# Splitting the first routing unit of a mixture-of-experts layer in two, and moving two batches' sums to GpSimd

## What was changed

Unit 0 becomes two units of two tiles (pairs 0 and 1), so the head has five units. The order of the head's steps on the five engines is rearranged for it. The first list still covers eight tiles, now units 0 to 2. The weighted sums of batches 0 and 1, done by VectorE in slots 22 and 23, go to GpSimd behind the scatters of slots 19 and 20. Of VectorE's guest work, batch 1's apply moves from slot 25 to slot 26; batch 0's statistics for the attention norm stay in slot 25 and wait for batch 0 alone. VectorE's wait for the constants at its start is left out.

```diff
@@ -50,7 +50,7 @@
 X_BANK, H_BANK, G_BANK, Y_BANK = 0, 1, 2, 3
 SECOND_G = 5
 ONE_G = 32
-FIRST_UNIT = GROUPS
+FIRST_UNIT = GROUPS + 1
 UNITS = FIRST_UNIT + BATCH
 FRONT = GT - 1
 CONSTS_SET = 12
@@ -59,7 +59,7 @@
 SCHED_AT = tuple(sum(SCHED_STEPS[:k]) for k in range(4))
 GATE_STEPS = 5
 PLACES = 4
-POOL_SUMS = 2
+POOL_SUMS = 0
 
 CONSTS = dict(bg=EXPERTS, iota8=EXPERTS, iota=SLOTS, round=ORDERS[0], room=EXPERTS, step=ORDERS[1], prow=1,
               gamma=D, beta=D, eye=P, wg=EXPERTS, ones_at=1)
@@ -67,17 +67,23 @@
 
 def unit_tiles(u):
 
-    return (GT * u, GT) if u < FIRST_UNIT else (BT * (u - FIRST_UNIT), BT)
+    if u < 2:
+        return BT * u, BT
+    return (GT * (u - 1), GT) if u < FIRST_UNIT else (BT * (u - FIRST_UNIT), BT)
 
 
 def unit_pairs(u):
 
-    return (2 * u, 2 * u + 1) if u < FIRST_UNIT else (PAIRS + u - FIRST_UNIT,)
+    if u < 2:
+        return (u,)
+    return (2 * u - 2, 2 * u - 1) if u < FIRST_UNIT else (PAIRS + u - FIRST_UNIT,)
 
 
 def pair_unit(q):
 
-    return (q // 2, 2 * (q % 2)) if q < PAIRS else (FIRST_UNIT + q - PAIRS, 0)
+    if q < 2:
+        return q, 0
+    return (q // 2 + 1, 2 * (q % 2)) if q < PAIRS else (FIRST_UNIT + q - PAIRS, 0)
 
 
 def sum_before(u):
@@ -85,7 +91,9 @@
 
 
 def stats_before(u):
-    return GT * min(u, FIRST_UNIT) + BT * max(0, u - FIRST_UNIT)
+    if u < 2:
+        return BT * u
+    return GT * (min(u, FIRST_UNIT) - 1) + BT * max(0, u - FIRST_UNIT)
 
 
 def turn_place(u):
@@ -514,7 +522,7 @@
                         rows2[:, q % 3, t, :], None).then_inc(scattered[r], 16)
 
             def add_beta(phase, g):
-                gp.wait_ge(ln_done, g + 1 if phase == 0 else FIRST_UNIT + 2 * g + 2)
+                gp.wait_ge(ln_done, g + 2 if phase == 0 else FIRST_UNIT + 2 * g + 2)
                 gp.tensor_tensor(x_tok[:, tiles(g), :], x_tok[:, tiles(g), :],
                                  bet.unsqueeze(1).broadcast_to([P, GT, D]), ALU.add).then_inc(beta_added, 1)
 
@@ -525,7 +533,8 @@
 
             def weighted_sums(b):
                 got = y_got[:, b % 2, :, :, :]
-                gp.wait_ge(a_ln_done, b)
+                if b >= 2:
+                    gp.wait_ge(a_ln_done, b)
                 gp.wait_ge(y_loaded[b], 32)
                 gp.wait_ge(share_steps, 3)
                 at = 3 * (b - POOL_SUMS)
@@ -554,6 +563,10 @@
                     gp.wait_ge(halved, 2)
                 if 12 <= i < 12 + GROUPS:
                     add_beta(0, i - 12)
+                if i == 19:
+                    weighted_sums(0)
+                if i == 20:
+                    weighted_sums(1)
                 if 21 <= i < 23:
                     post_rstd_of(i - 21)
                 if i == 24:
@@ -629,15 +642,15 @@
             gp.wait_ge(consts_set, CONSTS_SET)
             pre_rstd(0)
             second_ids(0)
+            pre_rstd(1)
             second_ids(1)
-            pre_rstd(1)
             second_ids(2)
             pre_rstd(2)
-            scatter(0, 0)
+            scatter(0, 0, 1)
             pre_rstd(3)
-            scatter(0, 1)
             scatter(1, 0, 1)
             second_ids(3)
+            pre_rstd(4)
             scatter(2, 0, 1)
             second_ids(4)
             scatter(3, 0, 1)
@@ -679,7 +692,7 @@
 
                 first, many = unit_tiles(u)
                 bank, col = turn_place(u)
-                if u in (2, 3) or u == FIRST_UNIT + BATCH - 1:
+                if 2 <= u < FIRST_UNIT or u == FIRST_UNIT + BATCH - 1:
                     pe.wait_ge(xt_copied, u - 1 if u < FIRST_UNIT else u)
                 pe.wait_ge(ln_done, u + 1)
                 for t in range(many):
@@ -720,7 +733,7 @@
 
             def totals(k):
 
-                last = (1, 3, FIRST_UNIT + 4, UNITS - 1)[k]
+                last = (2, 4, FIRST_UNIT + 4, UNITS - 1)[k]
                 back = 2 if k == 3 else 1
                 bank, col = total_place(k)
                 pe.wait_ge(chosen_steps, 2 * last + 2)
@@ -755,28 +768,31 @@
                 pe.wait_ge(consts_set, CONSTS_SET)
                 rank(0)
                 fold_w(0)
+                rank(1)
                 fold_w(1)
-                pe.wait_ge(rank_steps, 1)
-                totals(0)
-                rank(1)
+                transpose_x(2)
                 rest_w(0)
-                transpose_x(2)
+                router(2)
                 rest_w(1)
                 fold_w(2)
-                router(2)
                 transpose_x(3)
                 fold_w(3)
+                pe.wait_ge(rank_steps, 3)
+                totals(0)
+                rank(2)
                 rest_w(2)
                 router(3)
                 rest_w(3)
+                transpose_x(4)
                 pe.wait_ge(sched, 1)
-                rank(2)
+                rank(3)
                 fold_w(4)
                 fold_w(5)
+                router(4)
                 rest_w(4)
-                pe.wait_ge(rank_steps, 5)
+                pe.wait_ge(rank_steps, 7)
                 totals(1)
-                rank(3)
+                rank(4)
                 rest_w(5)
                 fold_w(6)
                 fold_w(7)
@@ -1260,26 +1276,27 @@
             def head():
                 copy_x(0)
                 second_rows(0)
+                copy_x(1)
                 second_rows(1)
-                copy_x(1)
-                second_rows(2)
                 act.wait_ge(b_loaded, 48)
                 act.activation(b1_hi, b_raw[0:EXPERTS, 0:HID], ACT.Copy).then_inc(b1_steps, 1)
                 high_w2(0)
                 high_w1(0)
+                second_rows(2)
                 high_w2(1)
                 high_w1(1)
+                copy_x(2)
                 low_w1(0)
-                copy_x(2)
                 low_w1(1)
-                second_rows(3)
                 high_w1(2)
                 copy_x(3)
                 high_w1(3)
                 high_w2(2)
+                second_rows(3)
                 low_w1(2)
                 high_w2(3)
                 low_w1(3)
+                copy_x(4)
                 second_rows(4)
                 high_w1(4)
                 high_w2(4)
@@ -1525,7 +1542,7 @@
             def pre_stats(u):
                 first, many = unit_tiles(u)
                 if u < FIRST_UNIT:
-                    vec.wait_ge(x_loaded[u], 16)
+                    vec.wait_ge(x_loaded[max(0, u - 1)], 16)
                 for t in range(first, first + many):
                     vec.bn_stats(fstats[:, t, :], x_tok[:, t, :]).then_inc(stats_done, 1)
                 vec.wait_ge(stats_done, stats_before(u + 1))
@@ -1763,26 +1780,32 @@
                 gating(0)
                 add_chosen(0)
                 logits_of(1)
+                pre_apply(2)
                 placing(0)
-                pre_stats(3)
                 gating(1)
                 add_chosen(1)
+                pre_stats(3)
                 placing(1)
-                pre_apply(2)
-                pre_apply(3)
                 split_b()
-                vec.wait_ge(b_steps, 3)
-                vec.wait_ge(b1_steps, 2)
                 logits_of(2)
                 gating(2)
                 add_chosen(2)
+                pre_apply(3)
+                pre_stats(4)
+                placing(2)
+                vec.wait_ge(b_steps, 3)
+                vec.wait_ge(b1_steps, 2)
                 rank_blocks(0)
-                placing(2)
                 logits_of(3)
                 gating(3)
                 add_chosen(3)
+                pre_apply(4)
+                placing(3)
+                logits_of(4)
+                gating(4)
+                add_chosen(4)
                 list_blocks(0)
-                placing(3)
+                placing(4)
                 for e in range(EXPERTS):
                     low_w2(e)
 
@@ -1994,13 +2017,16 @@
                     shares(0)
                 if 22 <= s < 24:
                     combine(s - 22, apply_part=False)
-                if 24 <= s < 26:
-                    combine(s - 24, sum_part=False)
+                if s == 24:
+                    combine(0, sum_part=False)
                 if s == 25:
-                    vec.wait_ge(x_done, 2)
+                    vec.wait_ge(x_done, 1)
                     a_norm(0, apply_part=False)
+                if s == 26:
+                    combine(1, sum_part=False)
                 if s == 27:
                     a_norm(0, stats_part=False)
+                    vec.wait_ge(x_done, 2)
                     a_norm(1, apply_part=False)
                 if s == 29:
                     rotate_cos(0, M0)
@@ -2062,7 +2088,6 @@
 
             vec.sem_inc(max_done, MAX_BUF)
             vec.sem_inc(att_done, 1)
-            vec.wait_ge(const_loaded, 32)
             head()
             blocks(0)
             attention()
```

## The program it belongs to

```python
x = x + 0.5 * ffn(layernorm(x), Wg, bg, W1, b1, W2, b2, gamma, beta)
x = x + attn(layernorm(x), w_q, w_k, w_v, w_o)          # rope, softmax
x = x + 0.5 * ffn(layernorm(x), Wg, bg, W1, b1, W2, b2, gamma, beta)

def ffn(x, ...):                     # D = 128, H = 512, E = 8
    logits = einsum('btd,de->bte', x, Wg) + bg
    top2_vals, top2_idx = top_k(logits, 2)
    combine = softmax(top2_vals) placed at top2_idx
    y = gelu(x @ W1[e] + b1[e]) @ W2[e] + b2[e]          # every expert e
    return layer_norm(x + sum_e combine_e * y_e, gamma, beta)
```

## The kernel as it stood

| what | before |
|---|---|
| time, median of 3 | 477.61 us |
| profiled execution, its time / its span | 475.04 / 473.2 us |
| mean granted TensorE clock | 0.914 |
| busy share: TensorE, VectorE, ScalarE, GpSimd | 84%, 70%, 55%, 47% |
| 0 to 30 us: TensorE / VectorE busy, clock | 20.02 / 18.39 us, 0.83 |
| 30 to 52 us: TensorE / VectorE busy, clock | 12.89 / 10.95 us, 0.61 |
| 120 to 132 us: TensorE / VectorE busy, clock | 9.70 / 11.16 us, 1.00 |
| first slot begins on TensorE | 53.20 us |
| TensorE idle just before 73.37 and before 75.67 us | 2.73 and 1.01 us |

### One profiled run, no edit

The page is one execution under the profiler, slowest core; times in us unless marked ns, Lnnn a source line. Parts: engine busy times, 40 slices in busy tenths (PEclk is TensorE's granted clock), DMA queues, the critical chain, the costliest instruction groups (busy, mean ns, idle before and its releaser), DMA issues.

```text
span 473.2 us, 10059 instructions
## 1 busy us (share of the span) xinstructions
PE 399.5 (84%) x3076; PEld 318.1 (67%) x3076; DVE 331.1 (70%) x1086; ACT 260.4 (55%) x525; POOL 224.0 (47%) x287
## 2 busy tenths in 40 slices
PE   5774887999899998988989898988987889999940
PEld 3451576899789876656666666665586779998830
DVE  5644762655977778888999899674355845558985
ACT  2332553766556555768576676755554356666610
POOL 5375653776544362423244543143046546644551
PEclk9775897999999998999999999979789789999985
DMA  9711541113111208960000000000101112133322
GB/s 276 280 57 36 182 110 52 46 57 97 55 53 41 69 24 262 325 219 24 2 29 7 25 12 13 11 24 24 46 30 56 46 45 57 57 111 94 110 62 69
DMA packets 33202, 37.79 MB, mean 80 GB/s; under 512 B 5504, under 2 KB 28032, under 8 KB 32752
## 3 DMA queue, kind: packets, MB, share of 16 engines
q1 hardware_dynamic: 28144, 27.36, 19.4%
q0 software_dynamic: 4544, 9.35, 5.8%
q10 hardware_dynamic: 464, 0.45, 0.4%
HBM read 26.71 MB, written 20.36 MB: 99 GB/s over the span
## 4 chain that ended last, share of the span: by engine, by line
PE 66%; DVE 13%; issue 7%; ACT 7%; another core or an unknown queue 3%; POOL 1%; DMA 1%; POOLq 0%; ACTq 0%; DVEq 0%
PE ps L1023 7%; PE ps L828 7%; PE ps L814 6%; PE ps L801 5%; PE ps L829 4%; PE ps L934 4%; PE ps L803 3%; PE ps L802 3%; PE ps L889 3%; PE ps L671 2%; PE ps L833 2%; PE ps L914 2%; ACT stage L1376 2%; PE ps L1032 2%
## 5 line engine op out<-in xcount | busy, mean ns | idle before, releaser
L1320 ACT ACTIVATE stage<-ps 128x512 f32<-128x512 f32 x78 | 46.6, 597 | 75.8 <-PE ps L803 60.2
L1904 DVE TENSOR_REDUCE ring_lo<-ps 128x4 fp32r<-128x1024 f32 x64 | 77.9, 1219 | 12.9 <-PE ps L923 11.3
L1376 ACT ACTIVATE stage<-ps 128x1024 f32<-128x1024 f32 x64 | 65.5, 1023 | 22.7 <-PE ps L934 21.8
L828 PE MATMUL ps<-w_hl,bg_hi 128*128 x234 | 66.9, 354 | 9.7 <-DVE stage L1805 6.7
L1797 DVE TENSOR_TENSOR ring_hi<-ps,bg_hi 128x512 fp32r<-128x512 f32 x78 | 53.8, 690 | 20.8 <-ACT bg_hi L1327 16.8
L829 PE MATMUL ps<-w_hl,ring_hi 128*128 x312 | 62.3, 241 | 0.0
L509 POOL DMA_INDIRECT sorted_x<-rows,place_at x32 | 32.4, 1012 | 60.8 <-DVE place_at L1612 49.6
L542 POOL DMA_INDIRECT expert_y<-stage x39 | 38.5, 988 | 46.0 <-DVE stage L1805 43.0
L542 POOL DMA_INDIRECT expert_y<-stage,arena x39 | 38.7, 993 | 44.6 <-DVE stage L1805 40.4
L1791 DVE TENSOR_TENSOR bx<-ps,bx 128x128 fp32r<-128x128 f32 x78 | 22.5, 289 | 50.2 <-ACT bx L1302 43.3
L829 PEld LDWEIGHTS ps<-w_hl,ring_hi 128*128 128x128 f32 x312 | 56.2, 199 | 0.0
(11 more groups left out here) (194 smaller groups left out, 954.2 us busy)
## 6 DMA issues: line engine op xcount, KB each, us to landing
sorted_x<-fill SPq DMA_DIRECT2D x8, 1096.5 KB, 16.7
stage<-w SPq DMA_DIRECT2D x16, 256.0 KB, 6.6
stage<-sorted_x SPq DMA_DIRECT2D x39, 64.5 KB
arena<-sorted_x SPq DMA_DIRECT2D x39, 64.5 KB
y_got<-expert_y SPq DMA_DIRECT2D x16, 128.0 KB, 2.3
stage<-expert_y SPq DMA_DIRECT2D x16, 128.0 KB, 2.4
x_tok<-x SPq DMA_DIRECT2D x4, 256.0 KB, 5.1
sorted_x<-rows,place_at POOLq DMA_INDIRECT x64
```

The source lines that it names most:

```text
L828: pe.matmul(both, bg_hi[:, s, c, :], w, start=(c == 0), stop=False, skip_group_check=True)
L1320: act.activation(g_full[:, s, :], ps[:, H_BANK, :], ACT.Gelu).then_inc(g_done, 1)
L1376: act.activation(prob[:, 2 * v:2 * v + 2, :], ps[:, at:at + 2, :], ACT.Exp, scale=SCALE)\
L1904: vec.tensor_reduce(shift_v[:, t, :, 24].rearrange("p (r g j) -> p r j g", r=2, g=2)[:, pair, 2 * jp:2 * jp + 2, :], ps[:, at:at + 2, :].r ...
```

## Timing with the edit

Change in run time: +0.71%.

The changed kernel takes 479.36 us, the median of 20 runs, beside 477.05 us for the kernel before in as many: the ratio is 1.0071, with a 95% interval of 1.0044 to 1.0099. That is 0.71% of 477 us, or 3.4 us slower. The ratios in this text leave out runs that took over 1.5% longer than the fastest of the same kernel, the medians don't, and the traces of the middle alone and of the router ahead of two folds are of such longer runs. The profiled execution took 477.94 us, with a span of 476.1 us and a mean granted clock of 0.900.

The account below looks back on a forecast made before the run. The prediction took the head as bound by latency through GpSimd's scatters and the second table, and the blocks near 120 us by VectorE; 477.6 less 2 (head) less 1 (middle) gave 474.6 us, range 470.5 to 479.0.

Parts of the forecast that it names:

- The first scatter earlier by 2 us: Head: the smaller first unit lets GpSimd's first scatter, at 18.33 us before, start about 2 us earlier.
- 1.5 to 2 us, taken out of the idle TensorE: Head: two thirds of the earlier start survive, 1.5 to 2 us, out of 3.7 us of idle TensorE.
- the second table: Head: the second table of blocks is loaded only when all 32 head scatters have landed; loads go out at 73.02 us.
- not shortened: End of the head: the weight splitting, with the first slot at 53.20 us, gets no shorter.
- The 3.7 us of idle TensorE: Head: TensorE idles 2.7 and 1.0 us around the loads at 73.02 us that follow the last head scatter.
- Perhaps 1 us by spreading the norms: Middle, slots 22 to 27: VectorE waits for GpSimd's sums, so little is saved there, perhaps 1 us by spreading norms.
- The strongest way to end slower: GpSimd's serial sums and delayed scatters hold VectorE 2 us longer in slots 22 to 27, head gains nothing: 479.6 us.

Follow-up runs that it names:

- the middle alone: Kernel before with GpSimd making the sums of batches 0 and 1 and VectorE's guest work spread as in the change, old head: 1.0058, 477.04 us beside 476.16.

## Looking back

### Why the prediction was wrong

**The outcome.** 474.6 us was forecast, with 470.5 to 479.0 as the range; 479.36 us was measured, and the ratio of 1.0071 (1.0044 to 1.0099) has the other sign. The main cause is the head: the gating of its last four tiles ends 2.3 us later (at 48.24 us, before at 45.92), they are placed 2.9 us later (at 51.98 us, before at 49.08), and the first slot begins on TensorE 3.2 us later (at 56.39 us, before at 53.20). With the head's change alone, and the sums back on VectorE, the ratio is 1.0077 (1.0042 to 1.0113), with slot 20 3.38 us late.

**The first scatter earlier by 2 us.** Right, and more than forecast: 15.45 us in place of 18.33, 2.9 earlier.

**"1.5 to 2 us, taken out of the idle TensorE": the step that failed.** The prediction took the scatters, and the second table behind them, for what bounds the stretch, carried the early start through to the end with a discount, and took the weight splitting that ends the head as it was ("not shortened"), with nothing for its coming later. Neither part held.
- The 3.7 us of idle TensorE were not a wait for the second table. Before, its 2.73 us ended with VectorE's reduction of slot 2 (the sum that makes the rows to be scattered), and slot 2 belongs to the first list. In the changed kernel TensorE stands idle for the same reduction, for 4.02 us until 79.21, so nothing was taken out; VectorE had stood for 3.00 and ScalarE for 3.49 us, until 78.5. Where the second list begins, between slots 8 and 9, TensorE waits in neither kernel (12.88 and 13.00 us busy in the 13 us from 84 to 97).
- What bounds the first slot is the last unit's gating, by two branches. On TensorE the last ranking, the remaining weight splits and the turning of the first slot's rows stand behind it; this branch ended last in both kernels (46.07 to 53.20 us before, 48.67 to 56.39 changed). On VectorE the first list, the last placing, eight low halves of W2 (4.9 us) and the first slot's rows stand behind it; with the router put early this one ended last, and TensorE waited 1.00 us for it. In nine traces, of the kernel before, the changed one and seven variants, slot 20 is reduced 70.3 to 71.6 us after the last placing, though that moves from 49.0 to 56.1 us and the first scatter from 15.4 to 18.3. A first list made 8.7 us earlier (with which the kernel took 1.0119 of the time before) did not help: the last logits were read at 49.13 us in place of 45.00, and slot 20 was reduced 2.8 us later.

**Why the last gating and placing are later.** Two things together, and the second was not foreseen. That the first costs is shown by the variants; that the stall takes up what they win is read from the traces, with no run in which the stall alone was changed.
- With five units in place of four, the last four tiles were normalised behind the gating of the unit ahead, at 35.84 us; before, the last eight tiles were normalised together from 22.64 to 24.8 us, and the last router ran at 31.5 us. TensorE then routed them behind two folds of 3.6 us in all, and idled 4.75 us until their gating was done. With the norm and the router put early, the last unit was placed at 50.52 us, 1.5 of the 2.9 us back (the kernel then took 1.0031 of the time before, 0.9987 to 1.0075).
- VectorE and ScalarE share a stall while GpSimd issues a burst of scatters. Before, it lay from about 31 to 42.4 us, and the last unit's gating came after it. In the changed kernel unit 2 was placed at 31.1 us, GpSimd's burst ran from 32.1 to 47.2, and the last gating and the list lay where its end stalls: each variant that brought work of the last unit forward into 43 to 49 us lost most of it there (5.9 us earlier logits gave 1.5 us; 3.0 gave 1.3).

So a stall in which VectorE's idle times had summed to 9.7 us went from its old place without any gain. Before, its last slow step was at 42.42 us and VectorE had 6.66 us from there to the last placing. In the changed kernel the last slow step is at 49.27 us, and the last placing comes 2.71 us later, at 51.98.

**"Perhaps 1 us by spreading the norms": a term with the wrong sign.** The waits were read well: sums of 2.6 us on GpSimd, each behind a scatter, were to hold VectorE for 1.6 us at the first and to end 3.7 us apart; it waited 1.58 and 1.93 us, and the sums ended 3.8 us apart. But waiting 1.58 and 1.93 us costs more than the 1.3 us that each sum took on VectorE. The slots with the waits took 3.46 and 3.81 us, before 3.08 and 3.09, so 1.1 us were lost; spreading the guest work gave 0.35 back. From slot 20 to 28 it is 23.38 us in place of 22.63, and 23.37 with the middle's change alone.

**The strongest way to end slower** was told as 479.6 us, from GpSimd's serial sums holding VectorE for 2 us while the head gains nothing. The number was near by luck, for the split was not: the sums cost 0.75 us, and the head lost 3.3.

**What stays open.** What the shared stall is. By VectorE's last slow step it ended 2.8 to 3.6 us after the last scatter of a burst was issued, in all nine traces: 42.4 after 38.98 in the kernel before, 49.1 after 46.14 with the list early, 48.8 after 45.87 with list and router early, 49.7 after 46.65 with the norm early, and 54.8 after 51.99 with the last folds early, where the burst was four scatters longer. So its end goes with the scatters. But GpSimd scattered from 18.3 to 29.7 us before and from 32.1 to 42 us in the changed kernel with VectorE at its full pace, so scatters alone don't start it. A kernel with a pause put between the scatters wasn't tried. The Trainium skill (Runtime: NRT & Kernel Launch, "Instruction fetch mechanics") says that each engine's sequencer fetches its next block of instructions by a DMA queue of its own. A late fetch would stop engines as seen; but the profile shows one instruction packet within the stall of the kernel before and none within the same stall of the kernel with the middle's change alone, so the traces don't bear it out.

Open is also why the kernel with the router alone ahead of the folds came out at 0.9973 (0.9926 to 1.0021), 1.0% under the changed kernel's ratio, when its slot 20 was only 1.34 us earlier, and why the middle alone came out at 1.0058 with 0.74 us in its slots. Both intervals are about 0.45% either way. For these two the medians of all runs lie nearer to the traces: 1.0014 with the router ahead of the folds beside 1.0048 for the changed kernel, 1.6 us apart, and 1.0018, 0.9 us, for the middle alone. For the head alone they lie farther off: 1.0046, 2.2 us, beside 3.38 us at slot 28. So the sizes of the parts are known to about 1 us only. What is said above of them rests on the traces, and the head's share on its own ratio as well.

### What to carry to other kernels

Ask of an early start what waits for the last part, not the first: splitting a serial stage into more units starts its consumer sooner, but each unit adds a round over all the engines' fixed orders, and here slot 20 followed the last round's placing by 70 to 72 us in every variant. Handing work to a slower engine pays only if its result is ready when wanted: 2.6 us on GpSimd, begun just before, cost more in waiting than 1.3 us on VectorE. When a stall disappears from a trace, look at whether the order, or the stall's trigger, has only moved.

### What was not expected of the hardware

During GpSimd's bursts of indirect scatters VectorE and ScalarE can both stand still or creep: VectorE's dependent steps of 0.2 us came 0.7 to 2.1 us apart, and ScalarE stood for 7.41, 8.19, 5.80 and 5.25 us in four traces, each to within 0.7 us of VectorE's release. The stretch moved with the bursts: by VectorE's last slow step it ended at 42.4 us before, at 48.8 to 49.7 us in the changed kernel and five variants of it, and at 54.8 us in the one whose burst was 4 scatters longer. A wait of the same kind stands among the changed kernel's slots: VectorE and ScalarE began again at 78.53 and 78.58 us, and TensorE had stood for 4.02 us. The head's milestones repeat well: the kernel before and the one with only its middle changed read the last logits at 43.37 and 43.28 us, both behind the stall.
